# Causal attention stages: twelve heads instead of eight exponentiated with the maximum as bias, one block copy moved to ScalarE, and outer products made one sequence earlier

## What was changed

- The first twelve heads are exponentiated with the maximum as bias, one instruction each; the last four are shifted by VectorE and exponentiated in one instruction. The maxima are taken over twelve and four heads instead of eight and eight.
- Block 2 of the transposed probabilities is copied by ScalarE, behind the twelve exponentials and ahead of the last one; VectorE copies block 3 alone.
- In l1_attn the outer products, their transposes and the copies of q and k are made for sequence n + 3 in slot n instead of n + 2.
- In l1_attn ScalarE's copy of the projected tokens stands ahead of the twelve exponentials, not behind them.
- On VectorE the last step of the layer norm stands behind the shift, ahead of the inverse.

```diff
@@ -1220,11 +1220,11 @@
                     root(n - 2, p)
                 if isinstance(n, int) and n == 0:
                     pool.wait_ge(sem["bias_ready"], 1)
-                if low_rank and within(n, 2, count):
-                    outer_products(n + 2, p)
                 residual_base(n, p)
                 if low_rank and within(n, 4, count):
                     stage_in(n + 4, p)
+                if low_rank and within(n, 3, count):
+                    outer_products(n + 3, 1 - p)
                 if not low_rank and within(n, 3, count):
                     stage_in(n + 3, 1 - p)
                 if not low_rank and within(n, 2, count):
@@ -1237,6 +1237,7 @@
                 stage_in(2, 0)
                 outer_products(1, 1)
                 stage_in(3, 1)
+                outer_products(2, 0)
             else:
                 stage_in(2, 0)
                 add_rotated(0, 0)
@@ -1273,15 +1274,15 @@
                 pe.wait_ge(sem["outer_" + t], n + 1)
                 if t == "q":
 
-                    if isinstance(n, int) and n < 2:
+                    if isinstance(n, int) and n < 3:
                         reach(pe, sem["q_copied"], n)
                     else:
-                        pe.wait_ge(sem["pT_second"], (n - 2) * 2 + 1)
+                        pe.wait_ge(sem["pT_first"], (n - 2) * 3)
                 else:
-                    if isinstance(n, int) and n < 2:
+                    if isinstance(n, int) and n < 3:
                         reach(pe, sem["k_copied"], n)
                     else:
-                        pe.wait_ge(sem["pT_second"], (n - 2) * 2 + 2)
+                        pe.wait_ge(sem["pT_second"], n - 2)
                 for c in range(4):
                     mm = pe.transpose(turned["qk".index(t)][:, c, :], outer[t][:, c, :], ident[:])
                 mm.then_inc(sem[t + "_turned"], 1)
@@ -1312,23 +1313,22 @@
                 if c == 0:
                     pe.wait_ge(sem["exp_first"], n + 1)
                     pe.wait_ge(sem["exp_second"], n + 1)
-                if c >= 2:
-                    pe.wait_ge(sem["pT_first"], n * 2 + c - 1)
-                elif low_rank:
-                    pe.wait_ge(sem["qk"[c] + "_copied"], upto(n + 2))
+
+                if c == 1:
+                    reach(pe, sem["pT_second"], n)
                 else:
-                    reach(pe, sem["pT_second"], (n - 1) * 2 + c + 1)
+                    reach(pe, sem["pT_first"], n * 3 + max(c - 1, 0))
                 if c < 2 and low_rank:
-                    reach(pe, sem["pT_second"], (n - 1) * 2 + c + 1)
+                    pe.wait_ge(sem["qk"[c] + "_copied"], upto(n + 3))
                 for j in range(4):
                     mm = pe.transpose(turned[c % 2][:, j, :], prob[p][:, 4 * j + c, :], ident[:])
                 mm.then_inc(sem["probs_turned"], 1)
 
             def weigh(n, p, c):
-                if c < 2:
-                    pe.wait_ge(sem["pT_first"], n * 2 + c + 1)
+                if c < 3:
+                    pe.wait_ge(sem["pT_first"], n * 3 + c + 1)
                 else:
-                    pe.wait_ge(sem["pT_second"], n * 2 + c - 1)
+                    pe.wait_ge(sem["pT_second"], n + 1)
                 if c == 0:
                     pe.wait_ge(sem["v_copied"], n + 1)
 
@@ -1373,12 +1373,12 @@
                 weigh(n, p, 1)
                 turn_probs(n, p, 3)
                 weigh(n, p, 2)
-                if low_rank and within(n, 2, count):
-                    turn_outer(n + 2, p, "q")
+                if low_rank and within(n, 3, count):
+                    turn_outer(n + 3, 1 - p, "q")
                 turn_late(n, p)
                 weigh(n, p, 3)
-                if low_rank and within(n, 2, count):
-                    turn_outer(n + 2, p, "k")
+                if low_rank and within(n, 3, count):
+                    turn_outer(n + 3, 1 - p, "k")
 
             if not low_rank:
                 pe.matmul(out_b[:, 1, :], vb[:], wo[:, 0, :], start=True, stop=True).then_inc(sem["bias_made"], 1)
@@ -1402,6 +1402,9 @@
                 project_v(0, 0)
                 turn_x(2, 0)
             scores(0, 0)
+            if low_rank:
+                turn_outer(2, 0, "q")
+                turn_outer(2, 0, "k")
             over_slots(pe, slot, count, 4)
             out_product(count - 1)
 
@@ -1449,13 +1452,13 @@
                 act.wait_ge(sem["max_ready"], 2 * n + 1)
                 reach(act, sem["probs_turned"], (n - 1) * 4)
                 reach(act, sem["halved"], n - 1)
-                for h in range(8):
+                for h in range(12):
                     i = act.activation(prob[p][:, h, :], score[:, h, :], ACT.Exp, bias=negmax[p][:, h:h + 1])
                 i.then_inc(sem["exp_first"], 1)
 
             def exps_second(n, p):
                 act.wait_ge(sem["shifted"], n + 1)
-                act.activation(prob[p][:, 8:16, :], prob[p][:, 8:16, :], ACT.Exp).then_inc(sem["exp_second"], 1)
+                act.activation(prob[p][:, 12:16, :], prob[p][:, 12:16, :], ACT.Exp).then_inc(sem["exp_second"], 1)
 
             def copy_pT(n, p, c):
                 act.wait_ge(sem["probs_turned"], n * 4 + c + 1)
@@ -1474,14 +1477,15 @@
                     copy_v(n + 1, 1 - p)
                 copy_pT(n, p, 0)
                 copy_pT(n, p, 1)
-                if within(n, 1, count):
-                    exps_first(n + 1, 1 - p)
                 if low_rank and within(n, 3, count):
                     copy_tok(n + 3, 1 - p)
                 if within(n, 1, count):
+                    exps_first(n + 1, 1 - p)
+                copy_pT(n, p, 2)
+                if within(n, 1, count):
                     exps_second(n + 1, 1 - p)
-                if low_rank and within(n, 2, count):
-                    copy_q(n + 2, p)
+                if low_rank and within(n, 3, count):
+                    copy_q(n + 3, 1 - p)
 
             copy_xT(0, 0)
             if low_rank:
@@ -1501,6 +1505,8 @@
                 copy_xT(2, 0)
             exps_first(0, 0)
             exps_second(0, 0)
+            if low_rank:
+                copy_q(2, 0)
             over_slots(act, slot, count, 4)
             copy_invT(count - 1)
 
@@ -1543,14 +1549,15 @@
 
             def maxima(n, p, b):
                 dve.wait_ge(sem["scores_ready"], n + 1)
-                dve.tensor_reduce(negmax[p][:, 8 * b:8 * b + 8], score[:, 8 * b:8 * b + 8, :], AX.X, ALU.max,
-                                  negate=True).then_inc(sem["max_ready"], 1)
+                heads = slice(12, 16) if b else slice(0, 12)
+                dve.tensor_reduce(negmax[p][:, heads], score[:, heads, :], AX.X, ALU.max, negate=True)\
+                   .then_inc(sem["max_ready"], 1)
 
             def shift(n, p):
                 dve.wait_ge(sem["max_ready"], 2 * n + 2)
                 reach(dve, sem["probs_turned"], (n - 1) * 4)
                 reach(dve, sem["halved"], n - 1)
-                dve.tensor_tensor(prob[p][:, 8:16, :], score[:, 8:16, :], copy_bcast(negmax[p][:, 8:16], S), ALU.add)\
+                dve.tensor_tensor(prob[p][:, 12:16, :], score[:, 12:16, :], copy_bcast(negmax[p][:, 12:16], S), ALU.add)\
                    .then_inc(sem["shifted"], 1)
 
             def copy_pT(n, p, c):
@@ -1605,17 +1612,16 @@
                     residual(n - 1, 1 - p)
                 if nxt:
                     shift(n + 1, 1 - p)
+                if within(n, -2, count):
+                    norm(n - 2, p)
                 if not low_rank and within(n, 2, count):
                     rotate(n + 2, p)
-                copy_pT(n, p, 2)
                 inverse(n, p)
                 copy_pT(n, p, 3)
                 if last:
                     moments(n - 1, 1 - p)
-                if within(n, -2, count):
-                    norm(n - 2, p)
-                if low_rank and within(n, 2, count):
-                    copy_k(n + 2, p)
+                if low_rank and within(n, 3, count):
+                    copy_k(n + 3, 1 - p)
 
             if low_rank:
                 copy_k(0, 0)
@@ -1626,6 +1632,8 @@
             maxima(0, 0, 0)
             maxima(0, 0, 1)
             shift(0, 0)
+            if low_rank:
+                copy_k(2, 0)
             over_slots(dve, slot, count, 4)
             scale_out(count - 1)
             norm(count - 2, 0)
```

## The computation

```python
A1 = jnp.einsum('bnhr,bmhr->bhnm', q1, k1)   # r = 4
A2 = jnp.einsum('bnhr,bmhr->bhnm', q2, k2)   # r = 8
logits = A1 * A2 * SCALE
logits = jnp.where(causal[None, None], -jnp.inf, logits)
attn = jax.nn.softmax(logits, axis=-1)
out = jnp.einsum('bhnm,bmhd->bnhd', attn, v).reshape(b, n, c)
return out @ Wo.T + bo
```

```python
q = apply_rope(q, cos, sin)
k = apply_rope(k, cos, sin)
att = jnp.einsum('bhqd,bhkd->bhqk', q, k) * (1.0 / math.sqrt(HS))
att = jnp.where(causal[None, None, :, :], att, jnp.float32(-10000000000.0))
att = jax.nn.softmax(att, axis=-1)
y = jnp.einsum('bhqk,bhkd->bhqd', att, v)
```

## Where the time went without the edit

| what | us |
|---|---|
| median of 3 runs | 8523.27 |
| the profiled execution, its time | 8536.97 |
| its span | 8535.2 |
| l1_attn: from one slot's first maximum to the next (1299.93 to 1309.97) | 10.04 |
| l1_attn, 1200 to 1600: busy PE, DVE, ACT, POOL | 337.90, 337.36, 233.79, 271.67 |
| l2_attn: from one slot's layer norm (L1594) to the next (3480.76 to 3490.26) | 9.50 |
| l2_attn, 3300 to 3700: busy PE, DVE, ACT, POOL | 328.34, 389.02, 198.74, 304.33 |
| ScalarE's copy of one transposed block (L1463), mean | 0.595 |
| VectorE's copy of one transposed block (L1559), mean in l1_attn and in l2_attn | 0.692, 0.684 |
| VectorE's shift of eight heads (L1553), mean in l2_attn | 1.209 |
| layer norm's last step on VectorE (L1594), mean in l1_attn and in l2_attn | 1.045, 2.029 |
| waits of TensorE for VectorE in one slot of l2_attn: output product, fourth weigh product, transposed inverse | 0.24, 0.32, 0.19 |
| wait of TensorE for VectorE before the fourth weigh product in one slot of l1_attn | 0.32 |

### Profiler output for the unedited kernel

The page is one execution under the profiler, slowest core; times in us unless marked ns, Lnnn a source line. Parts: engine busy times, 40 slices in busy tenths (PEclk is TensorE's granted clock), DMA queues, the critical chain, the costliest instruction groups (busy, mean ns, idle before and its releaser), DMA issues. The chain is left out here.

```text
span 8535.2 us, 178396 instructions
## 1 busy us (share of the span) xinstructions
PE 7146.0 (84%) x51734; PEld 4438.1 (52%) x52020; DVE 6002.1 (70%) x13472; ACT 4365.0 (51%) x14857; POOL 3050.8 (36%) x3813
## 2 busy tenths in 40 slices
PE   2389888798999988856999479998997888888895
PEld 1156555575666654434665356664553444444563
DVE  7968588853434449987776456666773888888787
ACT  0057355543333335435776256652223777777662
POOL 3356366630000017763222422231001333333465
PEclk5589899959999999988999789999998999999996
DMA  0000000000000000000000000000000000000000
GB/s 26 0 5 3 5 0 0 0 7 24 1 1 1 1 5 0 0 1 6 0 0 3 1 10 0 0 3 12 0 0 19 0 0 0 0 0 0 4 3 21
DMA packets 47181, 35.04 MB, mean 4 GB/s; under 512 B 26006, under 2 KB 41774, under 8 KB 46329
## 3 DMA queue, kind: packets, MB, share of 16 engines
q1 hardware_dynamic: 46969, 32.34, 1.4%
HBM read 28.13 MB, written 4.19 MB: 4 GB/s over the span
## 5 line engine op out<-in xcount | busy, mean ns | idle before, releaser
L1830 PEld LDWEIGHTS l_moe_y<-l_moe_wd,l_moe_hg 128*128 128x128 f32 x5888 | 733.0, 192 | 333.8 <-DVE l_moe_hg L2010 208.3
L1830 PE MATMUL l_moe_y<-l_moe_wd,l_moe_hg 128*128 128x128 f32 x5888 | 819.4, 283 | 28.2 <-DVE l_moe_hg L2010 23.8
L3227 ACT ACTIVATE l_attn_prob<-l_attn_score,l_attn_negmax 128x128 f32<-128x128 f32 x2048 | 729.2, 382 | 152.0 <-DVE l_attn_negmax L3354 151.9
L1803 PE MATMUL l_moe_u<-l_moe_xT,l_moe_wu 128*128 128x512 f32 x1472 | 764.0, 601 | 13.0 <-issue 12.8
L2010 DVE TENSOR_TENSOR l_moe_hg<-l_moe_h,l_moe_g 128x512 f32<-128x512 f32 x512 | 352.2, 688 | 580.6 <-ACT l_moe_h L1887 574.9
L1887 ACT ACTIVATE l_moe_h<-l_moe_u,l_moe_ub 128x512 f32<-128x512 f32 x576 | 393.8, 686 | 681.2 <-PE l_moe_u L1803 681.0
L499 ACT ACTIVATE l2x_a_prob<-l2x_a_score,l2x_a_negmax 128x128 f32<-128x128 f32 (+1 forms) x2048 | 679.4, 351 | 81.7 <-DVE l2x_a_negmax L617 81.6
L1757 POOL TENSOR_TENSOR l_moe_rstd<-l_moe_rstd,keep_minus_half 128x4 f32<-128x4 f32 x32 | 34.1, 1065 | 1657.0 <-DVE l_moe_rstd L2035 1657.0
L3107 PE MATMUL l_attn_score<-l_attn_kd,l_attn_qk 128*128 128x512 f32 x1024 | 526.2, 596 | 0.0
L3227 ACT ACTIVATION_READ_ACCUMULATOR l_attn_prob<-l_attn_score,l_attn_negmax 128x1 f32 x2048 | 453.9, 222 | 0.0
L3354 DVE TENSOR_REDUCE l_attn_negmax<-l_attn_score 128x4 f32<-128x512 f32 x512 | 350.7, 685 | 126.4 <-ACT l_attn_prob L3227 98.1
(11 more groups left out here) (473 smaller groups left out, 18963.6 us busy)
## 6 DMA issues: line engine op xcount, KB each, us to landing
out<-keep_x SPq DMA_DIRECT2D x1, 4096.0 KB, 15.9
l_xattn_kin<-in_ctxT SPq DMA_DIRECT2D x128, 19.2 KB, 1.9
l_moe_wu<-in_l_moe_wu SPq DMA_DIRECT2D x1, 2304.0 KB
l_moe_wd<-in_l_moe_wd SPq DMA_DIRECT2D x1, 2304.0 KB
l_xattn_cin<-in_ctxT SPq DMA_DIRECT2D x64, 19.2 KB, 2.0
l2x_ctx_c<-in_ctx SPq DMA_DIRECT2D x1, 1232.0 KB
l_compress_wck<-in_l_attn_wck SPq DMA_DIRECT2D x1, 1024.0 KB, 5.1
l_compress_wcv<-in_l_attn_wcv SPq DMA_DIRECT2D x1, 1024.0 KB, 7.1
```

The lines of the kernel that those rows point to most:

```text
L1803: pe.matmul(u_b[(p * J + j) % 2][:], wu[:, j, :], xT[p][:], start=True, stop=True).then_inc(sem["up_ready"], 1)
L1830: mm = pe.matmul(y_b[:, s, :], hg[(p * J + j) % 2][:, s * S:(s + 1) * S], wd[:, j, :], start=(j == 0 and s == 0 and not gate_bias), stop=( ...
L3227: i = act.activation(prob[b][:, j, :], score[b][:, j, :], ACT.Exp, bias=negmax[b][:, j:j + 1], accum_out=sums[p][:, b, 4 * j + c:4 * j + c ...
```

## Measured

Change in run time: +0.31%.

The changed kernel takes 8537.57 us (median of 12 runs, 8529.04 to 8564.18); the kernel before, in 12 runs beside it, 8517.67 us (8503.73 to 8530.17). The ratio is 1.0031, with a 95% interval of 1.0021 to 1.0042: slower by about 26 us, as the means of the 12 runs also say (25.8 apart; the two medians lie 19.9 apart). The profiled executions span 8535.2 us before and 8534.4 after, and do not show this: in the one of before the first 1000 us ran at a granted clock of 0.75, in the one of after at 0.99, and l1_attn began 22 us later (first input copy at 1033.9 against 1012.0). The two stages are therefore compared by their own lengths.

The account below looks back on a forecast made before the run. VectorE was taken to bound l2_attn and a ring through VectorE, TensorE and the k copy l1_attn; after the change, ScalarE's late block copy decides. 8523 plus 62 (+58, +4), less a little overlap, gave 8580 us, range 8535 to 8612.

Parts of the forecast that it names:

- its starting point of 8523: Whole kernel: the time in us to which the prediction added 62 for the two causal stages.
- +58 in l1_attn: l1_attn, 64 slots: third weigh product 1.77 us later, 0.55 and 0.32 won back, net +0.90 a slot.
- +4 in l2_attn: l2_attn, 64 slots: third weigh product 0.82 us later, 0.32, 0.19 and 0.24 won back, net +0.07 a slot.
- a little off for overlap: Whole kernel: a little less than 8523 + 62 for overlapping ends, giving 8580 us.
- how late the third product comes: Third weigh product, held by ScalarE's block copy after twelve exponentials: 1.77 us later in l1_attn, 0.82 in l2_attn.
- what TensorE wins back behind it: After the third weigh product: waits gone, 0.55 and 0.32 us in l1_attn; 0.32, 0.19 and 0.24 in l2_attn.
- +0.07 a slot: l2_attn: net us a slot, third weigh product 0.82 later less the waits won back; +4 us in all.
- the prediction's 0.24: l2_attn: us a slot to be won back at the output product.
- The other side: Third product not held by ScalarE: l2_attn falls 1.2 us a slot, l1_attn 0.87; about 8390 us; faster given 0.13.

## Afterwards

### Why the prediction was right in direction and wrong in size

The prediction was 8580 us, 57 more than its starting point of 8523: +58 in l1_attn, where TensorE would wait for ScalarE's copy of the third block behind twelve exponentials, +4 in l2_attn by the same wait, and a little off for overlap. Measured is a ratio of 1.0031, about 26 us more, with 51.5 more in l1_attn and 20.8 less in l2_attn by the traces.

**The cause of the slowdown.** In l1_attn the token copy and twelve exponentials stand on ScalarE ahead of the copy of the third block of transposed probabilities, and TensorE, in order, stands 1.69 us a slot before the third weigh product, which reads it. With that copy alone moved ahead of the last four exponentials, the wait fell to 0.67, l1_attn from 681.6 to 599.2 us and the kernel to 8448.48. With the split of eight and eight heads kept, so that eight exponentials and not twelve stood ahead of it, the wait was also 0.67 and the stage 596.8. Both stages are shorter than the 630.1 of before, with the rest of the change in place. With l1_attn left as it was and l2_attn changed, the kernel took 8495.85 us, faster than the 8514.32 of the kernel before beside it. So the loss is l1_attn's, and it is the place of the copy behind four further exponentials. About 33 of the 51.5 us are the delay itself; most of the rest came with a lower clock of TensorE (below).

**Right: how late the third product comes.** The prediction said 1.77 us later in l1_attn and 0.82 in l2_attn. Measured from the slot's output product, it comes 1.78 later (6.49 against 4.71) and 0.97 later (5.76 against 4.79). Twelve exponentials took 2.99 to 3.00 until the copy started, as scaled from eight. That l1_attn fits to 0.01 is luck: the exponentials started 0.53 behind the projection's end where the prediction counted 0.67 for the token copy, and the block copy took 0.74 until the product started where it counted 0.6. In l2_attn, which has no token copy ahead of them, the same 0.76 against 0.6 is the miss.

**Wrong: what TensorE wins back behind it.** This is the term that failed. The prediction added up the idle times that the rows showed for the vanished waits: in l1_attn 0.55 (the scores, for k) and 0.32 (the fourth weigh product), in l2_attn 0.32 (the same product), 0.19 (the transposed inverse) and 0.24 (the output product), so 0.87 and 0.75. From the third weigh product to the next output product the slots became shorter by 1.25 (5.32 to 4.07) and 1.34 (4.72 to 3.38). In l2_attn that turned +0.07 a slot into -0.37. The idle column counts from the end of the matmul before, but without a wait the next one starts before that end: the transposed inverse started 0.46 behind the transposed x and was called idle for 0.19; without the wait it starts 0.11 behind, so 0.35 was won. The fourth weigh product went from 0.65 to 0.20 behind the inverse, 0.45 won where 0.32 was shown, in both stages. In l1_attn the scores came 0.63 nearer to the masks (1.37 to 0.74) where 0.55 was shown, and the transposed inverse 0.18 nearer to the transposed x (0.29 to 0.11), where the row showed no idle and the prediction counted nothing. In l2_attn the output product came 0.53 nearer to the scores (1.60 to 1.07), where the row showed 0.46; the prediction's 0.24 is from one slot earlier, where the masks started 0.82 behind the fourth weigh product and not 0.58. Together these are the 1.25 and 1.34, within 0.01. The Trainium skill, "TensorE: Matmul & The Clock Gate", section "Step-by-step: what each phase is for", says that one matmul's drain overlaps the next one's fill, so that the spacing is shorter than the latency. The trace agrees: the transposed x is shown 0.27 long, and the next matmul starts 0.11 behind its start.

**Not foreseen: TensorE's clock in l1_attn.** A slot became 0.53 longer and not 0.90, which over 63 slots would be 33 us; the stage grew by 51.5. Most of the rest are eleven slots of 12.14 to 12.18 us among those of 10.56, by the starts of the output products. The view by stretches of 1 us of the kernel after shows what such a slot has (length, PE busy, PEld, DVE, ACT, POOL, then the granted clock, DMA share and GB/s):

```profile
1316.00:1317.00 1.00, 0.11 (x2) 0.00 (x0) 0.93 (x3) 1.00 (x5) 0.34 (x1) 1.00 0.00 0
1317.00:1318.00 1.00, 0.19 (x8) 0.16 (x8) 0.73 (x4) 1.00 (x4) 0.00 (x0) 1.00 0.00 0
1318.00:1319.00 1.00, 1.00 (x18) 0.67 (x11) 0.00 (x0) 0.41 (x2) 0.60 (x1) 1.00 0.00 0
1319.00:1320.00 1.00, 1.00 (x13) 0.80 (x13) 0.00 (x0) 0.99 (x4) 1.00 (x1) 0.78 0.00 0
1320.00:1321.00 1.00, 0.78 (x4) 0.39 (x4) 0.69 (x2) 0.00 (x0) 0.84 (x2) 0.50 0.00 0
1321.00:1322.00 1.00, 1.00 (x7) 0.17 (x5) 0.20 (x2) 0.00 (x0) 1.00 (x1) 0.50 0.00 0
1322.00:1323.00 1.00, 1.00 (x20) 1.00 (x24) 0.00 (x0) 0.00 (x0) 1.00 (x3) 0.52 0.00 0
```

Shortly behind the wait for the copy (busy 0.11 and 0.19) the clock fell to 0.50, that is from 2.4 to 1.2 GHz, and the transposes, the masks and the scores ran slower; such a slot costs 1.6 us more. Eleven of them are 17.7 us, which with the 33 makes up the 51.5 but for 0.4. In the kernel before, and in both kernels in which the wait was 0.67, the granted clock of the stretch from 1100 to 1600 was 1.00, in the changed kernel 0.97. The Trainium skill, on the same page, section "What's actually happening", says that the chip sets this clock by how busy TensorE has been recently; the traces agree in that, of this stretch, the clock fell only in the kernel with the 1.69 us wait. Every slot there has this wait and about one in six the fall; what exactly sets off a fall was not tried.

So l1_attn's +58 came close to +51.5 by luck, by two errors against each other: too little won back (0.37 a slot, 23 us too many), and the clock put at nothing (17.7 us too few).

**The other side.** The prediction's way to a faster kernel, that ScalarE would not hold the third product, did not come about: the product is held in both stages. In l2_attn the change gained all the same, since the waits for VectorE that it removed were worth more (1.34 a slot) than the third product's delay (0.97). What gained there was the new split of heads, by its shorter shift on VectorE: with eight heads, and all else as changed, TensorE stood 0.75 a slot before the transposed inverse, and the stage took 598.9 us, as before (597.6).

### What to carry to other kernels

What a wait costs on TensorE is read from start to start, against a place in the trace where the same two instructions follow each other without a wait; the idle shown beside a matmul was less here than what its removal gave back (0.19 against 0.35, 0.32 against 0.45). When a copy is handed to another engine, its place among that engine's instructions has to be costed, and not the balance of busy times alone: the same work took 8537.57 us with the copy behind twelve exponentials and 8448.48 with it behind eight. One function that serves two stages is to be costed for each: with the copy behind the eighth exponential either way, twelve heads instead of eight left l1_attn about where it was (599.2 against 596.8 us) and took l2_attn from 598.9 to 566.9.

### What the runs showed of the hardware that was not expected

The last step of the layer norm on VectorE took 2.03 us a slot in l2_attn before and 0.34 after, on the same 128x128 tile. Before, it ran beside GpSimd's halving of the probabilities, as the view in order of time shows:

```profile
3480.36 2.35 POOL L1201 TENSOR_TENSOR l_attn_half<-l_attn_prob 128x1024 f32<-128x1024 f32 x1
...
3480.76 2.03 DVE L1594 TENSOR_SCALAR keep_x<-l_attn_r,l_attn_mv,l_attn_rstd 128x128 f32 x1
```

After, it stands where GpSimd is idle, and the copy that spreads the inverse has come beside GpSimd's addition of the rotated terms (the same view):

```profile
3483.84 0.34 DVE L1601 TENSOR_SCALAR keep_x<-l_attn_r,l_attn_mv,l_attn_rstd 128x128 f32 x1
...
3485.66 0.73 POOL L1181 TENSOR_TENSOR l_attn_qk<-l_attn_pair,l_attn_rot 128x256 f32<-128x256 f32 x1
...
3485.70 0.78 DVE L1576 COPY l_attn_invb<-l_attn_inv 128x128 f32<-128x128 f32 x1
```

Both VectorE instructions end just behind the GpSimd instruction that they met: at 3482.79 behind 3482.71, and at 3486.48 behind 3486.39. That copy took 0.23 before. The Trainium skill, "SBUF — State Buffer", section "Who interferes with whom", says that VectorE and GpSimd share a pair of ports under an exclusive lock, which VectorE's copy and tensor_scalar instructions can take in their two-port modes, and that the one that comes later then stands until the other has finished; the trace agrees with these ends. The 1.69 us saved in the layer norm are not by themselves what l2_attn gained: with eight heads and all else as changed the step also took 0.34, and the stage was as long as before.
